# A routed mixture-of-experts kernel: a five-tile first phase planned from six tiles of tokens, and GpSimd pauses between scatters

**Profile.** The page is one execution under the profiler, slowest core; times in us unless marked ns, Lnnn a source line. Parts: engine busy times, 40 slices in busy tenths (PEclk is TensorE's granted clock), DMA queues, the critical chain, the costliest instruction groups (busy, mean ns, idle before and its releaser), DMA issues.

```text
span 341.8 us, 6515 instructions
## 1 busy us (share of the span) xinstructions
PE 297.5 (87%) x1972; PEld 260.5 (76%) x1972; DVE 229.5 (67%) x594; ACT 168.4 (49%) x361; POOL 149.2 (44%) x172
## 2 busy tenths in 40 slices
PE   8954869959999999897987797899999999997974
PEld 8744728757987988786876786899999999787331
DVE  2888965838678885766573667577766777565076
ACT  2898535528236864445550654455554555352032
POOL 2358876553314554464457362323443344424110
PEclk9985896998999999999999899999999999999999
DMA  6959524010520151011323544766878760970596
GB/s 179 348 201 311 171 75 106 16 47 37 152 61 15 35 147 41 33 46 34 92 62 112 76 169 162 279 202 225 302 245 293 279 215 29 324 230 17 172 380 185
DMA packets 42797, 52.17 MB, mean 153 GB/s; under 512 B 5622, under 2 KB 33530, under 8 KB 40844
## 3 DMA queue, kind: packets, MB, share of 16 engines
q1 hardware_dynamic: 36428, 40.57, 37.9%
q0 software_dynamic: 4320, 8.43, 7.2%
q10 hardware_dynamic: 2016, 2.76, 2.3%
HBM read 22.20 MB, written 14.26 MB: 107 GB/s over the span
## 4 chain that ended last, share of the span: by engine, by line
PE 57%; DVE 14%; ACT 10%; issue 9%; another core or an unknown queue 7%; DMA 1%; POOL 1%; POOLq 0%; DVEq 0%; ACTq 0%
PE bank L1449 10%; PE bank L1393 5%; PE bank L1402 4%; PE bank L1395 4%; PE bank L1404 4%; PE bank L1403 4%; PE bank L1394 4%; PE bank L1450 4%; PE bank L1433 4%; ACT rows L649 3%; PE bank L1495 3%; PE bank L1369 2%; PE bank L1189 2%; ACT hid_t L723 2%
## 5 line engine op out<-in xcount | busy, mean ns | idle before, releaser
L526 POOL DMA_INDIRECT y_dram<-stage,row x71 | 69.4, 977 | 128.4 <-DVE stage L1122 116.5
L710 ACT ACTIVATE stage<-bank 128x512 f32<-128x512 f32 x71 | 42.5, 598 | 80.0 <-PE bank L1395 30.3
L517 POOL DMA_INDIRECT rows_dram<-rows,slot_row x64 | 68.6, 1072 | 25.4 <-issue 18.0
L1449 PE MATMUL bank<-ew,hid_t 128*128 x284 | 73.9, 342 | 2.9 <-DVE stage L1122 2.2
L1449 PEld LDWEIGHTS bank<-ew,hid_t 128*128 128x128 f32 x284 | 54.1, 190 | 4.0 <-issue 3.9
L723 ACT ACTIVATE hid_t<-bank 128x512 fp32r<-128x512 f32 x71 | 40.9, 600 | 15.3 <-remote 6.2
L1393 PE MATMUL bank<-ew,row_t_hi 128*128 x82 | 36.5, 445 | 12.0 <-DVE row_t_lo L1100 10.0
L1106 DVE TENSOR_TENSOR stage<-bank,stage 128x512 f32<-128x512 f32 x41 | 28.3, 689 | 24.5 <-PE bank L1395 12.2
L1450 PE MATMUL bank<-ew,hid_t 128*128 x164 | 36.7, 224 | 0.0
L1113 DVE TENSOR_TENSOR hid_t<-bank,hid_t 128x512 fp32r<-128x512 f32 x41 | 28.0, 683 | 10.5 <-ACT hid_t L723 8.7
L1395 PE MATMUL bank<-ew,row_t_hi 128*128 x82 | 33.9, 413 | 0.0
(11 more groups left out here) (175 smaller groups left out, 700.7 us busy)
## 6 DMA issues: line engine op xcount, KB each, us to landing
u<-ew SPq DMA_DIRECT2D x10, 1024.0 KB
mix<-ew SPq DMA_DIRECT2D x5, 1024.0 KB
stage<-in_L_ffn_W SPq DMA_DIRECT2D x15, 256.0 KB
early<-in_L_attn_x SPq DMA_DIRECT2D x7, 512.0 KB, 6.4
row<-rows_dram SPq DMA_DIRECT2D x41, 64.5 KB
xn_dram<-early SPq DMA_DIRECT2D x4, 512.0 KB
u<-xn_dram SPq DMA_DIRECT2D x4, 512.0 KB
ew<-y_dram SPq DMA_DIRECT2D x8, 256.0 KB, 6.8
```

Of the source, the lines that this page charges most:

```text
L517: pool.indirect_dma_start(out=rows_dram[:, :], out_offset=bass.IndirectOffsetOnAxis(ap=slot_row[:, q % 2, at:at + 1], axis=0), in_=rows[:, ...
L526: pool.indirect_dma_start(out=y_dram[:, :], out_offset=bass.IndirectOffsetOnAxis(ap=row[:, k, D:ROW].bitcast(U32), axis=0), in_=y[:, t % Y ...
L710: act.activation(silu[:, t % 2], bank[:], ACT.Silu).then_inc(silu_done, 1)
L1449: pe.matmul(to, hi[:, at:at + P], w[c], start=(c == 0), stop=False, skip_group_check=True)
```

**Old kernel.**

| | before |
|---|---|
| time, median of 3 (lowest to highest) | 344.28 us (340.17 to 346.07) |
| profiled execution: its time, its span | 343.58 us, 341.8 us |
| mean granted TensorE clock | 0.959 |
| PE busy | 297.5 us (87%) |
| DVE busy | 229.5 us (67%) |
| ACT busy | 168.4 us (49%) |
| POOL (GpSimd) busy | 149.2 us (44%) |
| chain that ended last | PE 57%, DVE 14%, ACT 10%, issue 9% |

**Computes.**

```python
def _L0_ffn_ref(X, Wg, bg, W1, W2, W3):
    logits = jnp.einsum('btd,de->bte', X, Wg) + bg
    topv, topi = jax.lax.top_k(logits, S)              # S = 2
    w = jax.nn.softmax(topv, axis=-1)
    xs = X[:, :, None, :] * w[..., None]
    out = X
    for e in range(E):                                 # E = 8, hidden width 512
        h = jax.nn.silu(jnp.einsum('btsd,dh->btsh', xs, W1[e])) * jnp.einsum('btsd,dh->btsh', xs, W3[e])
        y = jnp.einsum('btsh,hd->btsd', h, W2[e])
        mask = (topi == e)[..., None]
        out = out + jnp.where(mask, y, 0.0).sum(axis=2)
    return out
...
    xn = _layernorm(x, axis=-1)                        # x: 16 x 256 x 128
    s = _L0_attn_ref(xn, ...)
    g = _silu(_L0_ffn_ref(xn, ...))
    return x + s * g
```

**Change tried.**

`KNOWN` names the token tiles that each single-tile phase is planned from: 6, 8, 16 and 24 in place of 8, 16 and 24. The numbers of tiles that are sure to be full are then 5, 9, 25 and 34, so that the phases have 5, 4, 16 and 9 single tiles, and there is one plan more. The first phase waits for the first 12 scatters of the first group; the last four signal another semaphore, which the second phase waits for. GpSimd raises two numbers per partition to a power, into a tile that nobody reads (`pause`), ahead of every other scatter: of rows from the thirteenth on, and of rows and results in the loop up to the first pair. The opening is put in another order: the plan of the first phase before the low parts of the weights of experts 3 and 6, the two tiles of `h_out(0)` after `row_lo(0)`, the x of the third group loaded at tile 2, its `inverse_deviation` inside the loop, and `low_parts` spread over four banks in place of three.

```diff
@@ -48,23 +48,26 @@
 MOST = K * TOK // P + E - 1
-SURE = [-(-(K * GT * P * (g + 1) - E * (P - 1)) // P) for g in range(NG - 1)]
...
+KNOWN = [6] + [GT * (g + 1) for g in range(NG - 1)]
+SURE = [-(-(K * P * n - E * (P - 1)) // P) for n in KNOWN]
+LONE = len(KNOWN)
 FULL = [min(n, 34) for n in SURE]
...
 PHASE = [b - a for a, b in zip([0] + FULL, FULL)] + [PAIRS, REST]
-WIDTH = [1] * (NG - 1) + [2, 1]
-OPENS = [sum(PHASE[:g]) for g in range(NG + 1)]
+WIDTH = [1] * LONE + [2, 1]
+OPENS = [sum(PHASE[:g]) for g in range(LONE + 2)]
 UNITS = [w for n, w in zip(PHASE, WIDTH) for _ in range(n)]
...
 TURN, YB = 12, 8
-FIRST_PAIR, WEIGHTS = OPENS[NG - 1], 3
+FIRST_PAIR, WEIGHTS = OPENS[LONE], 3
 def phase_of(j):
-    return max(g for g in range(NG + 1) if OPENS[g] <= j)
+    return max(g for g in range(LONE + 2) if OPENS[g] <= j)
@@ -100,10 +103,10 @@
...
              3: (22, (2, 1, 2, 1, 2, 2, 1, 2, 2, 1))}
-PLAN_AT = {1: 3, 2: 13, 3: 25, 4: 31}
-REST_AT = {0: 0, 1: 7, 2: 15, 3: 29}
-EACH = 2
-HALF = ROWS // 2
+PLAN_AT = {1: 1, 2: 4, 3: 13, 4: 25, 5: 31}
+REST_AT = {0: 0, 1: 3, 2: 7, 3: 15, 4: 29}
+EACH, TOGETHER = 2, 2
+HALF, EARLY = ROWS // 2, K * KNOWN[0]
 ROUTE_STEPS, PLAN_STEPS, REST_STEPS = 20, 16, 6
...
@@ -255,7 +260,9 @@
...
         pos_at = [b[:, 2 * GT * E:3 * GT * E] for b in route_bank]
-        count_at = [b[:, 3 * GT * E:3 * GT * E + E] for b in route_bank]
...
+        count_at = [banks[4][:, 3 * GT * E + E * n:3 * GT * E + E * (n + 1)] for n in range(2)] + [
+            b[:, 3 * GT * E:3 * GT * E + E] for b in route_bank[1:]]
         h_bank = ht_bank = gate_bank = banks[5:7]
...
@@ -407,7 +429,6 @@
...
                 weights(e)
-            tokens(2)
@@ -428,21 +449,25 @@
...
-                if g == NG:
+                if g > LONE:
                     sp.wait_ge(planned, 2 * (g + 1) + 1)
                     return
-                if g == NG - 1:
+                if g == LONE:
                     sp.wait_ge(filled, 1)
...
                     sp.dma_start(tiles_at(IDLE, 2), pad_rows).then_inc(pad_out, 16)
-                    sp.wait_ge(planned, 2 * NG + 1)
+                    sp.wait_ge(planned, 2 * LONE + 3)
                     for start in loaded(mybir.EngineType.SP, 2 * J, E, IDLE - 2 * P):
...
                 sp.wait_ge(planned, 2 * (g + 1))
-                for half in range(2):
-                    sp.wait_ge(sent[g][half], 16 * HALF)
+                if g == 0:
+                    sp.wait_ge(sent[0][0], 16 * HALF)
+                    sp.wait_ge(sent[0][1], 16 * (EARLY - HALF))
+                else:
+                    for half in range(2):
+                        half_sent(sp, g - 1, half)
...
@@ -517,7 +542,7 @@
...
                     out_offset=bass.IndirectOffsetOnAxis(ap=slot_row[:, q % 2, at:at + 1], axis=0),
-                    in_=rows[:, n], in_offset=None).then_inc(sent[q][n // HALF], 16)
+                    in_=rows[:, n], in_offset=None).then_inc(sent_by(q, n), 16)
@@ -528,6 +553,15 @@
...
+            pauses = [0]
...
+            def pause():
...
+                if pauses[0]:
+                    pool.wait_ge(paused, pauses[0])
+                pool.tensor_tensor(unread[:], half_power[:, 0:2], half_power[:, 0:2], ALU.pow).then_inc(paused, 1)
+                pauses[0] += 1
@@ -555,23 +589,37 @@
...
             inverse_deviation(1)
-            for q in range(2):
-                if q:
-                    row_ids(q, 0)
-                for n in range(HALF if q else ROWS):
-                    scatter_row(q, n)
-            inverse_deviation(2)
+            for n in range(ROWS):
+                if n >= EARLY and n % TOGETHER == 0:
+                    pause()
+                scatter_row(0, n)
+            row_ids(1, 0)
+            for n in range(HALF):
+                if n % TOGETHER == 0:
+                    pause()
+                scatter_row(1, n)
+            went = [0]
...
+            def paced():
...
+                if went[0] % TOGETHER == 0:
+                    pause()
+                went[0] += 1
...
                 for t in range(TILE[j], TILE[j] + UNITS[j]) if j < J else ():
+                    for q, at in STATS_AT.items():
+                        if t == at + 2:
+                            inverse_deviation(q)
                     for q in ROWS_SENT:
...
                                 row_ids(q, n // HALF)
+                            paced()
                             scatter_row(q, n)
-                    for q, at in STATS_AT.items():
-                        if t == at + 2 and q > 2:
-                            inverse_deviation(q)
                 for d in sent_down(j) if j < J else (J - 2, J - 1):
+                    if j < FIRST_PAIR:
+                        paced()
                     scatter_result(d)
...
@@ -928,32 +976,40 @@
...
                 units, at, width = PHASE[g], OPENS[g], float(WIDTH[g] * P)
-                if g == NG and n < 3:
+                if g > LONE and n < 3:
                     return
+                if g == 1 and n == 0:
...
+                    return
+                count = counts[:, E:] if g == 1 else counts[:, 0:E]
                 if n > 0:
...
                 if n == 0:
-                    dve.wait_ge(count_ready, g + 1)
-                    then(dve.tensor_copy(count[:], count_at[g][0:1, :]))
+                    dve.wait_ge(count_ready, g + 1 if g else 2)
+                    if g:
+                        then(dve.tensor_copy(count, count_at[g][0:1, :]))
+                    else:
+                        then(dve.tensor_copy(counts[:], banks[4][0:1, 3 * GT * E:3 * GT * E + 2 * E]))
                 elif n == 1:
-                    dve.sem_inc(count_seen, 1)
-                    if g == NG - 1:
+                    if g != 1:
+                        dve.sem_inc(count_seen, 1 if g else 2)
+                    if g == LONE:
                         dve.wait_ge(made, 14)
-                        then(dve.tensor_tensor(padded[:], count[:], extra[:], ALU.add))
+                        then(dve.tensor_tensor(padded[:], count, extra[:], ALU.add))
                     else:
-                        then(dve.tensor_copy(padded[:], count[:]))
+                        then(dve.tensor_copy(padded[:], count))
                 elif n == 2:
...
                     then(dve.tensor_tensor(left_i[:], tiles_i[:], used[:], ALU.subtract))
-                elif n == 4 and g == NG:
+                elif n == 4 and g > LONE:
...
                     then(dve.tensor_scalar(units_i[:], left_i[:], WIDTH[g] - 1, None, ALU.arith_shift_right))
-                elif n == 5 and g == NG:
+                elif n == 5 and g > LONE:
                     then(dve.tensor_scalar(avail[:], units_i[:], 0.0, None, ALU.max))
...
@@ -1044,15 +1100,13 @@
...
                 routing(1, n)
-            weights_lo(3)
             weights_hi(5)
+            weights_hi(7)
             for n in range(CHOSEN, ROUTE_STEPS):
                 routing(1, n)
-            weights_hi(7)
-            h_out(0, 0)
-            h_out(0, 1)
             for n in range(PLAN_STEPS):
                 planning_step(0, n)
+            weights_lo(3)
             weights_lo(6)
@@ -1123,6 +1177,8 @@
...
             row_lo(0)
+            h_out(0, 0)
+            h_out(0, 1)
             for j in range(J):
...
@@ -1218,6 +1274,9 @@
...
                 pe.wait_ge(prefix_done, q + 1)
+                if q == 0:
+                    pe.matmul(count_at[0], ones_bf[:], prefix[:, :, KNOWN[0]], start=True, stop=True,
+                              skip_group_check=True).then_inc(count_ready, 1)
                 to = pos_at[q].rearrange("p (e i) -> p e i", e=E)
...
@@ -1323,13 +1382,13 @@
...
                     pe.wait_ge(split_hi, 4)
-                else:
-                    pe.wait_ge(w_laid, 3 * n)
                 for m in range(3):
-                    pe.matmul(banks[m][:], ident[:], ew_raw[PLACE[e]][:, m * HID:(m + 1) * HID], start=True, stop=False,
+                    if 3 * n + m >= 4:
+                        pe.wait_ge(w_laid, 3 * n + m - 3)
+                    pe.matmul(laid_bank(e, m)[:], ident[:], ew_raw[PLACE[e]][:, m * HID:(m + 1) * HID], start=True, stop=False,
                               skip_group_check=True)
                     at = e * EC + m * NC
-                    pe.matmul(banks[m][:].rearrange("p (c d) -> p c d", c=NC), minus_r[:], ew[:, at:at + NC, 0],
+                    pe.matmul(laid_bank(e, m)[:].rearrange("p (c d) -> p c d", c=NC), minus_r[:], ew[:, at:at + NC, 0],
                               start=False, stop=True, skip_group_check=True).then_inc(lay_ready, 1)
...
```

More of the change, by code:

```diff
@@ L113 @@
 PLACE = (0, 1, 2, 3, 0, 1, 2, 0)
-X_LOAD_AT, XN_STORE_AT = {3: 9}, {2: 9, 3: 18}
+X_LOAD_AT, XN_STORE_AT = {2: 2, 3: 9}, {2: 9, 3: 18}
 TAIL_AT = {52: 0, 53: 1, 54: 2, 55: 3}
@@ L190, in build @@
         keep_sum = sb("keep_sum", [P, E, GT + 1], F32)
-        half_power = sb("half_power", [P, GT], F32)
```

(46 more changed lines are left out.)

**Effect.** New time over old: 0.9612, so faster.

| | before | after |
|---|---|---|
| time, median (lowest to highest) | 344.62 us (340.17 to 346.07, 10 runs) | 329.84 us (329.43 to 331.09, 10 runs) |
| ratio to before, 95% interval | | 0.9612, 0.9575 to 0.9649 |
| profiled execution, span | 341.8 us | 328.3 us |
| PE busy | 297.5 us (87%) | 293.2 us (89%) |
| GpSimd busy | 149.2 us (44%) | 183.5 us (56%) |

The kernel is faster by 3.9% by the ratio in the table (the two medians alone give 4.3%, 14.8 us), and its times spread by 1.7 us where those of before spread by 5.9. The starts of the tiles' `silu` tell where it was won: 6.8 us up to tile 13, 7.5 us more by tile 26 and another 7.3 us by tile 33; then 8 us are given back at one place, the opening of the pairs. From there to the end the lead of the kernel after changes by less than 1 us.

The account below looks back on a forecast made before the run. The prediction took the opening to be bound by the wait for the sixteenth row scatter. About 3.5 us of gain less 0.5 to 1 us given back made 3 us net: 341.2 us, range 335.5 to 346.

Parts of the forecast that it names:

- the 3 us net: Whole kernel: about 3.5 us of gain less 0.5 to 1 us given back, giving 341.2 us.
- the earlier opening: Opening: row loads wait for 12 scatters, not sixteen, and go out near 43 us in place of 48.59 us.
- the pauses as a pure cost: GpSimd, 115 to 205 us: pauses add 13 us to 66 us of scatters in 90 us; room is left.
- 0.5 to 1 us given back: Later openings: waits reappear, as the last scatters of a group come about 1 us later.
- The first product: Opening: first expert product near 47.5 to 48 us in place of 51.57 us, 3.5 to 4 us earlier.
- The low part of expert 6's weights: Opening, VectorE: 1.74 us of work that still gates the first product, coming 1 to 1.5 us earlier.
- the plan moved up: Opening: the plan comes some 3 us earlier, with expert 3's low part and two tiles of `h_out` behind it.
- A shorter wait: 50 to 60 us, clock granted at 0.66: a shorter wait may give back another microsecond, not counted on.
- The length of a pause: GpSimd: a power of 2 numbers estimated at about 0.5 us, from 1.67 us for 8 numbers.
- The strongest case on the other side: A power costs 1.67 us whatever its size: 26 pauses take 43 us, kernel about 360 us; no chance of its own.
- 26 were counted on: GpSimd, 115 to 205 us: some 26 pauses were expected to fall there, adding 13 us.

**Why the prediction was wrong.**

The prediction named 341.2 us, 335.5 to 346, and gave 0.18 to faster by over 2%; the kernel took 329.84 us. The direction was right, but for another reason than the one given: the 3 us net were to come from the earlier opening, and the pauses were booked as a cost. The medians differ by 14.8 us, nearly five times the forecast, and nearly all of it comes from the pauses.

**The step that failed: the pauses as a pure cost.** The prediction said that the pauses only take room on GpSimd and make the scatters that open phases about 1 us later, 0.5 to 1 us given back. They are the main cause of the gain: put into the old kernel by themselves they bring it from 344.75 to 331.57 us, and the new kernel without them takes 342.38 us. A pause here is a power of two numbers per partition on GpSimd, 0.74 us long, ahead of every other scatter. The last row scatter came 13 us earlier, at 192.33 in place of 205.36 us. With them go waits of ACT and DVE that end where the profile finds no engine whose work ended: 42.4 us of idle time before, the longest 7.9 us, none after. In the longest, ACT waits on for 4.4 us after its product is done, while GpSimd scatters at some 1.3 us from start to start. The dose shows that pauses, waits and time go together: 0, 5.3, 15.5, 20.6 and 31.1 us of pauses in the new kernel leave 38.8, 36.4, 24.1, 14.3 and 0 us of such waits, and 342.4, 342.5, 335.5, 332.9 and 329.8 us of time; 31.9 us in half as many, longer pieces leave 6.8 us and 330.8 us. That late signals are the link between pauses and time is read from this and from the waits; what holds a signal up no run shows.

**What stood in the profile before.** From 140 to 220 us TensorE was idle for some 12 us, and the chain that ended last gave 7% of the span to "another core or an unknown queue" on a kernel of one core; after, that entry is gone. The prediction did not ask what ended this idle time. ACT's waits on "remote", the profile's word for a releaser that it doesn't find, would have pointed there.

**The opening: right in its order, too large in its size.** The first product was put at 47.5 to 48 us and came at 49.04: 2.5 us earlier than before, not 3.5 to 4. The low part of expert 6's weights was to come 1 to 1.5 us earlier and did not move (46.61 against 46.68 us), and the plan moved up by 1.7 us, not 3 (its last step starts at 44.87 against 46.61 us). And alone, without pauses, the new opening gains 0.1 us at the first product, behind a late signal of 2.3 us to VectorE that ends at 42.19 us, and 2.4 us at the end of the kernel.

**The clock: right in its level, the reason not shown.** A shorter wait was named as a gain of perhaps a microsecond, left out of the sum, from 50 to 60 us, where the granted clock was 0.66. It became 1.00, which is the level of 2.4 GHz, and the first product of 0.79 us became one of 0.49 us. But it was 1.00 too in the new kernel without pauses, whose first product came only 0.1 us earlier than before (51.47 us); what it was worth was not measured.

**The length of a pause: near.** It was estimated at 0.5 us from one power of 8 numbers (1.67 us) and measured 0.74 us. The strongest case on the other side, 1.67 us each whatever the size and 360 us in all, did not come true: 42 pauses took 31.1 us. Between 115 and 205 us there are 24 of them, where 26 were counted on. GpSimd has little room left, though: from 140 to 180 us it is busy 33.9 of 40 us, nearly all the rest being the 0.2 to 0.3 us between its instructions. TensorE has no idle time in these 40 us, so this costs nothing there; but the last row scatter, which the pairs wait for, stands at the end of such a row, and GpSimd's share of the chain that ended last rises from 1 to 14%.

**Given back at the pairs.** At the last single tile the kernel is 21.6 us ahead of before, at the first pair only 13.5 us, since the rows of the last group are not there. The lines of the kernel after (timeline):

```profile
192.33 1.04 POOL L542 DMA_INDIRECT rows_dram<-rows,slot_row  x1 [0.19 <-issue]
...
195.76 1.35 SPq L499 DMA_DIRECT2D row<-rows_dram  x2
...
198.75 0.38 ACT L752 ACTIVATE row_t_hi<-bank 128x256 fp32r<-128x256 f32 x1 [7.02 <-PE bank L1428]
```

The last scatter is issued at 192.33, its group's rows are loaded from 195.76 us on, and ACT, which waited 7.02 us, can copy the turned rows at 198.75 us. So the end of the kernel moved by about what GpSimd's last row scatter moved: 13 us. Dropping the pauses from tile 22 on made that scatter later still (196.9 us) and the kernel 3.1 us slower.

Part of what is given back is the clock. In the kernel after TensorE stands idle for 6.2 us ahead of 198.03 us, and from 195 to 205 us its granted clock is 0.66. With one pause of double length in four scatters its idle time there is 3.0 us and the clock stays at 1.00: the rows are loaded 2.0 us later (197.73 us), and the first pair's `silu` starts at the same time (202.62 against 202.59 us). The lines (span, busy us of PE, PEld, DVE, ACT, POOL; PE clock, DMA share, GB/s), first of the kernel after, then of that one:

```profile
200.00:205.00 5.00, 5.00 (x32) 5.00 (x32) 2.13 (x4) 1.64 (x4) 0.99 (x1) 0.69 1.00 367
...
200.00:205.00 5.00, 5.00 (x43) 4.92 (x44) 2.75 (x5) 2.70 (x5) 0.98 (x1) 1.00 0.99 349
```

**What stays open** is where the signals are held. The Trainium skill ("DMA: Bandwidth & Descriptors", section "SWDGE vs HWDGE vs iDMA") says that GpSimd computes a pair of descriptors for each DMA operation and appends it to rings, which the DMA engines drain packet by packet. A backlog of the scatters' packets is not what the trace of before shows: in the run of six scatters from 146.91 to 154.24 us each scatter's 32 packets have ended some 0.9 us after its instruction, for the last as for the first, and late signals of 1.2 to 2.4 us end at 152.69, 155.62 and 155.67 us all the same. No run shows the rings themselves.

The same section says that VectorE, in one of its fast modes, locks GpSimd out of the memory that holds these rings. No run here shows such a lock by itself: the scatter at 38.52 us takes 2.29 us, against a median of 0.96 us, beside a subtraction of VectorE of 1.75 us from 38.07 us and a cast of 0.95 us from 39.73 us. It is an unlikely cause of the late signals after 50 us, as from there on no scatter of before takes over 1.3 us.

The loading of code is a rival that is not fully excluded. The longest wait of before, to 188.13 us, ends 0.3 us after an instruction packet has ended, and that of 7.9 us in the new kernel without pauses, to 186.02 us, 0.1 us after one. Of the other 15 waits of before none ends within 0.6 us of one. And all pauses that helped were powers: whether GpSimd standing idle for as long would do the same was not tried.

**What to carry to other kernels.**

Where several engines stop together and go on at the same moment, during or behind a row of GpSimd's indirect scatters, look at the scatters' spacing before the engines' own work: here 0.74 us of pause for every two scatters, which otherwise start every 1.27 us, was worth 12.5 to 13.2 us of 344. An instruction added to an engine that is half idle isn't only a cost to be fitted in; try it alone. And when a stretch speeds up, look for the opening that waits for the slowest feeder next: of 21.6 us won by tile 33, 8 stayed at the first pair.

**What the runs showed of the hardware that was not expected.**

- A product of TensorE that ended at 183.7 us let ACT go on only at 188.13 us, with nothing between them in the program but a semaphore, while GpSimd issued scatters back to back; DVE was released in the same moment.
- 42 instructions of 0.12 us between the scatters changed nothing (342.54 us against 342.38), 42 of 0.74 us took off 12.5 us, and 21 of 1.52 us did nearly as well (330.82 against 329.84 us).
- The packets of back-to-back scatters kept step with their instructions, some 0.9 us behind the end of each, while signals between other engines came late.
- A power of 2, 7 and 8 numbers per partition took GpSimd 0.74, 1.52 and 1.67 us.
- The spread of ten times was 5.9 us before, 4.3 us with the new opening and no pauses, and 1.7 us with both.
